# Two expert passes and a space stage: row buffers freed by y, ScalarE alone on the relu of six early tiles, and a reordered end of the space stage

### What is the reference?

```python
x = x + attn_a(_layernorm(x), ...)
x = x + ffn(_layernorm(x), router_w, router_b, W1, b1, W2, b2)
x = x + attn_b(_layernorm(x), ...)
x = x + ffn(_layernorm(x), router_w, router_b, W1, b1, W2, b2)

def ffn(x, ...):                  # D = 128, FF = 512, 8 experts, top 2
    logits = jnp.einsum('bsd,de->bse', x, router_w) + router_b
    topk_scores, topk_idx = jax.lax.top_k(logits, TOP_K)
    topk_gates = jax.nn.softmax(topk_scores, axis=-1)
    ...
    def expert_step(acc, params):
        w1, bb1, w2, bb2, c = params
        h = jax.nn.relu(jnp.einsum('bsd,df->bsf', x, w1) + bb1)
        y = jnp.einsum('bsf,fd->bsd', h, w2) + bb2
        return (acc + y * c[..., None], None)
```

### Which lines change?

Three things are done together.

- Index and gate are read from x_in itself where y is made. The copy of them (`destinations`), its four buffers and its semaphore are gone. SP waits for y of the tile that held the buffer before it loads the next rows into it.
- In tiles 4 to 9 of the first pass and 2 to 7 of the second, ACT does all four relu blocks and DVE none.
- At the end of the space stage the rounding of the tile counts, the last residual sum and the routing of the last two pairs are put into another order on DVE; ACT copies the first W1 of the pass ahead of the exponential of the last margin; six calls' worth of keep_busy matmuls (12 matmuls) ahead of the last transposition are left out.

The registers of the first group's experts are also read once instead of twice (not shown in the diff).

```diff
@@ -37,6 +37,7 @@
 ROW = D + 2
 SCATTER_AT = 2, 0
 PLAN_AT = 2, 0
+ALL_HIDDEN = range(4, 10), range(2, 8)
 LN_MAX = float(2 ** 60)
 TWO_PI_1 = 6.28125
 TWO_PI_2 = round((2 * np.pi - TWO_PI_1) * 2 ** 20) / 2 ** 20
@@ -783,6 +784,9 @@
         dve.wait_ge(self.s.moved, upto.k + 1)
         self.own(dve, nc.vector.tensor_tensor(self.count[:], m.next_slot[:], m.c["base"], ALU.subtract))

+    def early_tiles(self, dve):
+        self.rounded(dve, 0.5 / P - 0.5)
+
     def rounded(self, dve, shift):
         v = self.nc.vector
         self.own(dve, v.tensor_scalar(self.tiles[:], self.count[:], 1.0 / P, shift, ALU.mult, ALU.add))
@@ -820,7 +824,6 @@

     def early_plan(self, dve):
         v, m = self.nc.vector, self.m
-        self.rounded(dve, 0.5 / P - 0.5)
         self.own(dve, v.tensor_tensor_scan(self.tiles_to[:], m.c["ones"][:, 0:E], self.tiles[:], 0.0, ALU.mult, ALU.add))
         self.own(dve, v.tensor_tensor(self.tiles[:], self.tiles_to[:], self.tiles[:], ALU.subtract))
         self.own(dve, v.tensor_scalar(self.untaken[:], self.tiles_to[:], float(EARLY), None, ALU.min))
@@ -1330,6 +1333,7 @@
             if is_last(n):
                 r.early_counts(dve, n.step(-2))
                 r.vector_slots(dve, n.step(-2))
+                r.early_tiles(dve)
                 r.early_plan(dve)
             mask_b(n)
             if not is_last(n) and not is_first(n) and not is_first(n.step(-1)):
@@ -1576,14 +1580,13 @@
     s = Names()
     s.x_t_ps, s.x_t, s.w1, s.h_ps, s.h_act, s.h_dve, s.y_ps, s.y = \
         semaphores(ctx, nc, prefix, "x_t_ps x_t w1 h_ps h_act h_dve y_ps y")
-    s.where, s.w2 = semaphores(ctx, nc, prefix, "where w2")
+    (s.w2,) = semaphores(ctx, nc, prefix, "w2")
     begun = sb("begun", 1)
     s.y_raw, s.begun = semaphores(ctx, nc, prefix, "y_raw begun")
     loaded = semaphores(ctx, nc, prefix, "rows_in0 rows_in1 rows_in2 rows_in3")
     stored = semaphores(ctx, nc, prefix, "rows_out0 rows_out1 rows_out2 rows_out3")
     x_in = [sb(f"x_in{j}", ROW) for j in range(GROUP)]
     to = [sb(f"to{j}", 1, dt=U32) for j in range(GROUP)]
-    where = [sb(f"where{j}", ROW - D) for j in range(GROUP)]
     x_t = [sb(f"x_t{j}", P) for j in range(2)]
     w2 = [sb(f"w2_of_tile{j}", FF) for j in range(GROUP)]
     w1 = [sb(f"w1_of_tile{j}", FF) for j in range(GROUP)]
@@ -1624,7 +1628,7 @@
     def sync(sp, turn, last, rows_in):
         def load(t, q, j):
             row = plan_value(sp, t, ROWS - P)
-            wait(sp, s.where, t + NTILE * turn - GROUP + 1)
+            wait(sp, s.y, t + NTILE * turn - GROUP + 1)
             sp.dma_start(x_in[j][:], rows_in[bass.ds(row, P), :]).then_inc(loaded[j], 16)

         def group(q):
@@ -1660,6 +1664,9 @@
                                              y[j][:], None).then_inc(stored[j], 16)

         over_groups(pool, group)
+
+    def is_one_of(t, turn, tiles):
+        return isinstance(t, int) and t - NTILE * turn in tiles

     def is_tile(q, j, t):
         return isinstance(q, int) and q * GROUP + j == t
@@ -1733,6 +1740,10 @@
             second_weights(dve, j, owner)

         def hidden(t, j, owner):
+            if is_one_of(t, turn, ALL_HIDDEN[turn]):
+                return
+            if is_one_of(t, turn, range(ALL_HIDDEN[turn].stop, ALL_HIDDEN[turn].stop + 1)):
+                dve.wait_ge(s.h_dve, t)
             wait(dve, s.h_ps, t + 1)
             wait(dve, s.y_ps, t - 1)
             for f in range(FB // 2, FB):
@@ -1741,26 +1752,20 @@
             ins.then_inc(s.h_dve, 1)


-        def destinations(t, j):
-            wait(dve, s.x_t_ps, t + 1)
-            nc.vector.tensor_copy(where[j][:], x_in[j][:, D:]).then_inc(s.where, 1)
-
         def result(t, q, j, owner):
             wait(dve, stored[j], q * 16 + of_slot(j, turn))
             wait(dve, s.y_ps, t + 1)
             nc.vector.tensor_tensor(y_raw[j][:], y_ps[j % 2][:, 0:D], m.b2[:, bass.ds(owner * D, D)], ALU.add).then_inc(s.y_raw, 1)
-            nc.vector.tensor_copy(to[j][:], where[j][:, 0:1])
+            nc.vector.tensor_copy(to[j][:], x_in[j][:, D:D + 1])
             wait(dve, s.y_raw, t + 1)
-            nc.vector.tensor_scalar(y[j][:], y_raw[j][:], where[j][:, 1:2], None, ALU.mult).then_inc(s.y, 1)
+            nc.vector.tensor_scalar(y[j][:], y_raw[j][:], x_in[j][:, D + 1:D + 2], None, ALU.mult).then_inc(s.y, 1)

         def group(q):
-            owner = experts_of(dve, q)
+            owner = first_owners["dve"] if is_tile(q, 0, 0) else experts_of(dve, q)
             for j in range(GROUP):
                 if ends(q, j):
                     break
                 t = q * GROUP + j + NTILE * turn
-                if not ends(q, j + 2):
-                    destinations(t + 2, (j + 2) % GROUP)
                 result(t, q, j, owner[j])
                 if isinstance(q, int):
                     route_after(q * GROUP + j)
@@ -1823,13 +1827,19 @@

             if isinstance(t, int) and t in (NTILE * turn, NTILE - 1 + NTILE * turn):
                 act.wait_ge(s.h_ps, t + 1)
-            for f in range(FB // 2):
-                ins = nc.scalar.activation(h[j % 2][:, f, :], h_ps[j % 2][0][:, P * (f % 2):P * (f % 2) + P],
+            alone = is_one_of(t, turn, ALL_HIDDEN[turn])
+            if alone:
+                act.wait_ge(s.h_dve, t)
+            for f in range(FB if alone else FB // 2):
+                ins = nc.scalar.activation(h[j % 2][:, f, :], h_ps[j % 2][f // 2][:, P * (f % 2):P * (f % 2) + P],
                                            ACT.Relu, bias=m.b1[:, bass.ds(owner * FB + f, 1)])
-            ins.then_inc(s.h_act, 1)
+                if f == 1:
+                    ins.then_inc(s.h_act, 1)
+            if alone:
+                ins.then_inc(s.h_dve, 1)

         def group(q):
-            owner = experts_of(act, q)
+            owner = first_owners["act"] if is_tile(q, 0, 0) else experts_of(act, q)
             for j in range(GROUP):
                 if ends(q, j):
                     break
@@ -1974,7 +1984,6 @@
         into(FIRST2)
         over_pairs(body, NPAIR)
         r.tensor_ranks(pe, LAST2.step(-1))
-        keep_busy(pe, m, m.bank[4], 6)
         r.tensor_transposed(pe, LAST2)
         r.tensor_logits(pe, LAST2)
         keep_busy(pe, m, m.bank[4], 4)
@@ -2107,17 +2116,24 @@
         sum_into_x(dve, FIRST2.step(1))
         statistics(FIRST2.step(1))
         over_pairs(body, NPAIR)
-        r.vector_logits(dve, LAST2.step(-1))
-        r.vector_marks(dve, LAST2.step(-1))
+        before = LAST2.step(-1)
+        r.early_tiles(dve)
         end(LAST2)
         r.norm_stats(dve, LAST2, s.x3)
-        r.vector_gates(dve, LAST2.step(-1))
+        r.add_bias(dve, before)
         r.norm_moments(dve, LAST2)
+        r.find_tops(dve, before)
+        r.subtract_tops(dve, before)
         r.norm_ends(dve, LAST2)
-        r.vector_place(dve, LAST2.step(-1))
+        r.find_indices(dve, before)
+        r.pick(dve, before)
+        r.mark(dve, before)
+        r.mark_both(dve, before)
+        r.vector_gates(dve, before)
+        r.vector_place(dve, before)
         r.early_plan(dve)
+        r.vector_choose(dve, LAST2)
         first_weights(dve, LAST2)
-        r.vector_choose(dve, LAST2)
         r.vector_place(dve, LAST2)

     def scalar(act, first_weights):
@@ -2167,8 +2183,9 @@
         r.scalar_margin(act, LAST2.step(-1))
         r.scalar_norm(act, LAST2)
         r.scalar_normed(act, LAST2)
-        r.scalar(act, LAST2)
+        r.scalar_transposed(act, LAST2)
         first_weights(act, LAST2)
+        r.scalar_margin(act, LAST2)

     def gpsimd(pool):
         def body(n):
```

More of the change, by code:

```diff
@@ L1600, in experts @@
     LASTQ = NGROUP - 1
+    first_owners = {}
     def ends(q, j):
@@ L1726, in vector_first @@
         r.early_planned(dve, last)
-        owner = experts_of(dve, 0)
+        owner = first_owners["dve"] = experts_of(dve, 0)
         for t in range(2):
@@ L1795, in vector @@
             nc.vector.memset(begun[:], 0.0).then_inc(s.begun, 1)
-        owner = experts_of(dve, 0)
+        owner = first_owners["dve"]
         for t in range(2):
-            destinations(t + NTILE * turn, t)
             hidden(t + NTILE * turn, t, owner[t])
@@ L1807, in scalar_first @@
         r.early_planned(act, last)
-        owner = experts_of(act, 0)
+        owner = first_owners["act"] = experts_of(act, 0)
         for t in range(3):
@@ L1844, in group @@
                     r.scalar_margin(act, last)
-        owner = experts_of(act, 0)
+        owner = first_owners["act"]
         x_transposed(NTILE * turn, 0)
```

### What does the profiler show before the change?

One profiled execution on the slowest core, in us unless ns is written; L12 is line 12 of the kernel. 1 busy time (PEld: TensorE's weight loads), 2 busy tenths in 40 slices (PEclk: granted clock), 3 DMA queues, 4 the chain that ended last, 5 costly groups with the idle time before them and its releaser, 6 DMA issues.

```text
span 473.1 us, 12730 instructions
## 1 busy us (share of the span) xinstructions
PE 395.2 (84%) x3453; PEld 341.0 (72%) x3453; DVE 358.0 (76%) x1552; ACT 247.2 (52%) x696; POOL 181.2 (38%) x235
## 2 busy tenths in 40 slices
PE   0499899999999997797999999578778789999930
PEld 0286677878778785696999998466656679999930
DVE  4447878888888886768988982789887589898834
ACT  1547284654737452444677750565542355777710
POOL 4799500303203032425454541005456334544530
PEclk9979999999999997789999999976775799999985
DMA  7990000000000000113332213201011213222218
GB/s 169 272 231 2 1 0 3 25 1 25 13 13 24 3 24 13 51 51 87 81 81 67 67 50 107 84 1 42 29 40 43 70 54 86 80 68 72 61 56 240
DMA packets 41059, 29.41 MB, mean 62 GB/s; under 512 B 5936, under 2 KB 37456, under 8 KB 41008
## 3 DMA queue, kind: packets, MB, share of 16 engines
q1 hardware_dynamic: 31488, 17.19, 14.7%
q0 software_dynamic: 4544, 9.38, 6.0%
q10 hardware_dynamic: 4976, 2.23, 1.7%
HBM read 16.23 MB, written 12.55 MB: 61 GB/s over the span
## 4 chain that ended last, share of the span: by engine, by line
PE 63%; DVE 17%; ACT 6%; issue 6%; DMA 5%; DVEq 2%; ACTq 1%; POOLq 0%
PE banks L1693 13%; PE banks L1683 13%; PE banks L1056 3%; PE banks L972 3%; PE banks L1048 2%; DMA results<-expert_results 2%; PE banks L439 2%; PE banks L1089 2%; PE banks L1079 2%; PE banks L990 2%; PE banks L1099 2%; PE banks L1008 2%; PE banks L1040 2%; PE banks L997 2%; DMA x_rows<-in_L_attn_a_x_dram 2%
## 5 line engine op out<-in xcount | busy, mean ns | idle before, releaser
L761 POOL DMA_INDIRECT expert_inputs<-ro_rows,ro_slots x64 | 62.7, 980 | 179.3 <-DVE ro_slots L755 164.4
L1659 POOL DMA_INDIRECT expert_results<-ex_y,ex_to x78 | 75.3, 965 | 85.9 <-DVE ex_y L1754 77.1
L1693 PE MATMUL banks<-ex_w_of_tile,ex_h 128*128 128x128 f32 x624 | 85.6, 281 | 8.8 <-DVE ex_h L1739 8.8
L1683 PE MATMUL banks<-ex_x_t,ex_w_of_tile 128*128 128x128 f32 x624 | 86.5, 284 | 2.0 <-ACT ex_x_t L1819 2.0
L1693 PEld LDWEIGHTS banks<-ex_w_of_tile,ex_h 128*128 128x128 f32 x624 | 77.5, 195 | 11.7 <-DVE ex_w_of_tile L1722 8.6
L1683 PEld LDWEIGHTS banks<-ex_x_t,ex_w_of_tile 128*128 128x128 f32 x624 | 79.3, 199 | 3.0 <-ACT ex_x_t L1819 3.0
L1739 DVE TENSOR_SCALAR ex_h<-banks,b 128x128 f32<-128x128 f32 x156 | 46.9, 340 | 5.6 <-PE banks L1683 5.3
L1827 ACT ACTIVATE ex_h<-banks,b 128x128 f32<-128x128 f32 x156 | 48.3, 360 | 3.8 <-PE banks L1683 3.8
L1819 ACT COPY ex_x_t<-banks 128x128 f32<-128x128 f32 x78 | 20.7, 265 | 54.4 <-PE banks L1675 54.4
L1804 ACT COPY ex_w_of_tile<-w 128x512 f32 x78 | 47.9, 618 | 2.3 <-issue 1.8
L1722 DVE COPY ex_w_of_tile<-w 128x512 f32 x78 | 35.7, 459 | 4.7 <-issue 1.0
(11 more groups left out here) (269 smaller groups left out, 836.3 us busy)
## 6 DMA issues: line engine op xcount, KB each, us to landing
ex_x_in<-expert_inputs SPq DMA_DIRECT2D x78, 65.0 KB
w<-in_L_ffn_W_dram SPq DMA_DIRECT2D x1, 2048.0 KB, 9.2
w<-in_L_ffn_W_dram SPq DMA_DIRECT2D x8, 256.0 KB, 7.1
results<-expert_results SPq DMA_DIRECT2D x6, 256.0 KB, 4.8
expert_results<-ex_y,ex_to POOLq DMA_INDIRECT x78
expert_inputs<-zero_rows SPq DMA_DIRECT2D x2, 520.0 KB, 9.6
expert_inputs<-zero_rows SPq DMA_DIRECT2D x16, 65.0 KB
expert_inputs<-ro_rows,ro_slots POOLq DMA_INDIRECT x64, 2.4
```

Of the source, the lines that this page charges most:

```text
L761: self.nc.gpsimd.indirect_dma_start(rows_out[:, :], bass.IndirectOffsetOnAxis(ap=self.slots[n.k % SETS][:, 2 * u + k:2 * u + k + 1], axis= ...
L1659: nc.gpsimd.indirect_dma_start(rows_out[:, :], bass.IndirectOffsetOnAxis(ap=to[j][:], axis=0), y[j][:], None).then_inc(stored[j], 16)
L1683: mm = pe.matmul(h_ps[j % 2][f // 2][:, P * (f % 2):P * (f % 2) + P], w1[j % GROUP][:, P * f:P * f + P], x_t[j % 2][:], start=True, stop=True)
L1693: mm = pe.matmul(y_ps[j % 2][:, 0:D], h[j % 2][:, f, :], w2[j][:, D * f:D * f + D], start=(f == 0), stop=(f == FB - 1))
```

### How long did it take before?

| | |
|---|---|
| median of 3 runs | 477.13 us (476.63 to 481.77) |
| profiled execution, its time and span | 474.91 us, 473.1 us |
| PE, DVE, ACT, POOL busy in the span | 395.2, 358.0, 247.2, 181.2 us |
| relu on DVE (L1739), 156 blocks | 46.9 us, mean 340 ns |
| relu on ACT (L1827), 156 blocks | 48.3 us, mean 360 ns |
| copy of index and gate on DVE (L1746), 78 | 13.2 us, mean 169 ns |
| matmuls of keep_busy on PE (L439), 120 | 33.3 us, mean 421 ns |

### Did it help?

The edit cost 3.4% of the run time.

The changed kernel took 492.71 us (median of 4 runs, 491.96 to 495.27), the kernel before 477.56 us (4 runs): the ratio is 1.034, 95% interval 1.030 to 1.038. It is slower by 15.2 us. The spans of the two profiled executions are 490.3 and 473.1 us.

What follows compares the result with a forecast made beforehand. TensorE was taken to pace steady tiles at 1.895 us until loads waiting for y bound them; 21 - 5.2 - 1.5 gave about +14 us, with shorter landings a little likelier, so 489 us, 8 in 10 between 475 and 501.

Steps and rivals of the forecast that it cites:

- The loop: Steady tiles of both passes: start, landing, transposition, result and y take 4.53 us per two tiles instead of 3.79.
- the landing: Steady tiles: a 65 KB load of rows lands 2.2 us after its start, inside the two-tile cycle of 4.53 us.
- the 57 tiles of the prediction: Steady part of both passes: about 57 tiles lose 0.37 us each, +21 us.
- the 21 forecast: Steady part of both passes: loads waiting for y cost +21 us, 0.37 us a tile on about 57 tiles.
- the sum of about +14: Whole kernel: 21 - 5.2 - 1.5, about +14 us; shorter landings a little likelier, so 489 us.
- The early tiles: Early tiles, bound by VectorE: without twelve relu blocks and the copies, 2.9 us saved, in the second pass about 2.3.
- the small copies of index and gate: Early tiles: taking these off VectorE, together with twelve relu blocks, counts towards the 5.2 us gain.
- The end of the space stage: Reordering fills VectorE's 1.10 us wait before the logits' bias and starts ScalarE's weight copies before its margin: -1.5 us.
- the cost in clock: End of the space stage: removing keep-busy matmuls may cost some clock; left at zero.
- The strongest way to the other side: Steady tiles: loads land within 1.46 us, leaving only gains, about 470 us; faster by over 1% had 0.15.

### Why was the prediction right, and where its sizes were off?

**Main cause.** The kernel got slower because a row buffer is free only when y of its tile is done, two tiles later than with the small copy of index and gate; the loads of rows then hold TensorE, whose transposition waited 14.5 us for them in all, where before it waited for none. With the copy put back alone, the rest of the change in place, the kernel took 473.2 us, 0.5% less than the kernel before; with only this part made to the kernel before it took 497.1 us against 475.6. With the copy one tile ahead instead of two it took 474.6 us.

**The loop.** The prediction said that a load waiting for y would close a loop over two tiles (start, landing, transposition, result, y) of 4.53 us, longer than TensorE's 3.79 us. That is what the trace of the changed kernel shows, with 4.22 us in one turn and 2.13 us a tile on average against 1.89. The step mis-sized is the landing: it was taken as 2.2 us, after a 64 KB load at the start of the kernel with 2.3 us, and is 1.9 us (1.7 to 2.6). The 46 tiles from tile 15 to 38 of both passes lost 10.84 us, or 0.236 us each, so the 57 tiles of the prediction would cost 13.4 us, where it had 21. A page's figure would have been hardly better: the Trainium skill, "DMA: Bandwidth & Descriptors", section "Anatomy of one DMA", has about 2.0 us fixed plus the bytes at 436 GB/s for a DMA issued by GpSimd, by which an estimate for 65 KB is 2.15 us; the measured 1.9 us of these loads issued by SyncE decides.

**What the prediction left out.** It counted tiles 8 to 15 as steady ones. There SyncE also issues eight tail DMAs (the zero rows behind each expert's last row), and a load with a tail takes it 2.22 us, more than a tile takes TensorE; then it waits for the last tail to land before it may load tile 16. With two tiles of lead this was hidden. Without it, the stretches from tile 8 to 15 of the first pass and 5 to 15 of the second lost 11.2 us. If the loop costs there what it costs behind them, it is 17 tiles times 0.236, or 4.0 us; the other 7.2 us are put down to SyncE's queue by subtraction, and no run has this share by itself. That this queue is on the path there was shown by reading each tail's row three times in the changed kernel: 1.09 us more for each of 16 tails made the two passes 15.2 us longer up to tile 15, with the tiles behind them no longer than they were. Middle and steady stretches lost 22.0 us together, against the 21 forecast. That these are near each other is luck: 7.6 us were counted too much, and 8.6 us left out (the 7.2 us, and the loop on six more tiles). So the sum of about +14, forecast as 489 us or +12, met a measured +15.2 us with two terms wrong by more than 7 us each.

**The early tiles.** The prediction had a gain of 5.2 us from taking twelve relu blocks of 128x128 off VectorE in each pass. Measured are 2.20 and 2.75 us in the changed kernel, 5.0 together, and 2.70 and 1.68 us with this part alone, of which 2.0 and 1.2 us are left at tile 15. The prediction said that the small copies of index and gate count here too; with them taken off alone these tiles gained 0.28 us in the first pass and lost 0.20 us in the second. With the relus moved alone the kernel took 471.0 us against 475.6, a gain of 1.1% (0.5 to 1.7%), the only part of the change that was seen to earn anything.

**The end of the space stage.** The prediction had -1.5 us. From the last result of the first pass to the first of the second it is 92.68 us before and 93.00 us after; over all eight kernels timed it is 92.7, 92.9 and 94.7 us without the new order and 90.0 to 94.2 us with it. No gain is seen, and one of 1.5 us would be lost in this spread; the new order was not run alone. With the relus moved and the new order together (the copy put back) the kernel took 473.2 us, with the relus alone 471.0, which gives no sign of a gain from the order, though 2.2 us are within the noise of these runs. The term stays open. The traces do show something that stands against it. The prediction left the cost in clock at zero. The granted clock between 366 and 375 us before, and in the two stretches up to the first result after, is the figure behind the five busy times:

```profile
366.00:375.00 9.00, 6.32 (x34) 5.18 (x34) 4.52 (x27) 2.80 (x8) 3.53 (x5) 0.83 0.31 74
```

```profile
366.00:377.00 11.00, 7.73 (x26) 5.87 (x25) 8.78 (x60) 3.83 (x12) 7.74 (x8) 0.50 0.16 46
377.00:384.00 7.00, 5.29 (x22) 4.49 (x22) 2.64 (x13) 1.56 (x6) 2.14 (x4) 0.50 0.24 55
```

Keep-busy matmuls are products whose result nobody reads. Before, twelve of them ran for 5.4 us ahead of the last transposition, and the granted clock was 1.00, that is 2.4 GHz, from 366 to 371 us and 0.61 from there to the first result. After, TensorE had waited 2.1 us for VectorE's marks there, and stayed at half of its speed, 1.2 GHz. The twelve, the eight keep-busy matmuls that both kernels have, and the first eight matmuls of the pass, before and after:

```profile
359.85 5.44 PE L439 MATMUL banks<-const 128*128 128x256 f32 x12
...
366.44 1.97 PE L439 MATMUL banks<-const 128*128 128x256 f32 x8
...
371.05 1.27 PE L1683 MATMUL banks<-ex_x_t,ex_w_of_tile 128*128 128x128 f32 x8 [0.84 <-ACT ex_x_t L1819]
```

```profile
372.44 3.76 PE L440 MATMUL banks<-const 128*128 128x256 f32 x8
...
379.09 2.08 PE L1690 MATMUL banks<-ex_x_t,ex_w_of_tile 128*128 128x128 f32 x8 [0.35 <-ACT ex_x_t L1823]
```

The eight take 1.97 us in all three kernels that keep the twelve and 3.60 to 3.76 us in all five without them. For the first eight matmuls of the pass it is less plain: 2.08 us after against 1.27, but 2.07 us also in the kernel that only frees the buffers by y and keeps the twelve. The clock of 1.00 behind twelve products in a row, and of 0.50 where TensorE had been waiting, agrees with the Trainium skill, "TensorE: Matmul & The Clock Gate", section "Part 1: The HAM clock gate", by which the throttled state is the default and activity releases it. As the five kernels also have the other order, it is not shown that the clock stayed low because the twelve are gone.

**The strongest way to the other side** was that the loads land within 1.46 us of their start. Then only the gains would have been left, about 470 us. The shortest landing took 1.7 us, and the loop held TensorE.

### What carries over to other kernels?

A small copy that frees a buffer early can be worth far more than its own time: here 0.16 us of VectorE bought two tiles of lead for the loads, and leaving it out cost 20 us. Before moving a release to a later point, add up the loop it closes (release, issue, landing, first use, and the work up to the next release) and set it against the slowest engine's time for as many tiles as the loop spans (two here, with four buffers); then look at the issuing queue for a stretch in which it has other DMAs to issue, since that is where the lead is spent. The Trainium skill says the same of a load in "DMA: Bandwidth & Descriptors", section "Rules for kernel authors" (issue it early, compute, wait for it late), and the run with the copy back alone, 473.2 against 492.7 us, shows it. The order of an engine's work also decides when a release happens: with the copy put back right ahead of y, in its own tile's step, the buffer came free 0.97 us after the result's matmuls, where y alone had freed it after 0.91 us, and the kernel took 490.3 us.

### What did the runs show of the hardware?

- The 65 KB loads of rows, issued by SyncE, land 1.9 us after their issue (1.7 to 2.6), with the stores of y in flight beside them.
- A read of one plan value into a SyncE register, with the work on registers behind it, takes 0.55 us of its queue (231.06 to 231.61 us, and again to 232.16 in the kernel with three reads), more than the 0.35 us of the DMA instruction that uses it. The load itself (TENSOR_LOAD) takes 0.26 to 0.28 us of that, 48 times. The Trainium skill, "DMA: Bandwidth & Descriptors", section "Latency and other measured facts", has about 600 ns as the floor of a tensor_load; here the trace has less than half of it, and the measurement decides.
- The lead of the loads worked as a threshold: with the buffer freed one tile ahead, 23 steady tiles took 44.4 and 43.3 us, against 49.0 when y freed it and 43.6 when it was freed two tiles ahead; where SyncE also had the tails to issue, only part of the loss came back (15.6 and 23.8 us, against 18.5 and 26.2, and 13.4 and 20.2, in one execution of each).
